# A layer loop on one core: zero, one or two expert groups a step by a table, small projections moved to the expert banks, convolution in two parts

### What does this kernel compute?

```python
h = _L0_tok_ref(x, ...)                      # 16 x 256 x 512, from a state space kernel
h = h + _L0_attn_ref(_layernorm(h), ...)     # a Mamba block, 16 sequences of 256 tokens
h = h + _L0_ffn_ref(_layernorm(h), ...)      # attention with 16 routed experts

# Mamba block, D=512, ED=1024, N=16 states, 4 taps, rank of dt 128
u = x * jax.lax.rsqrt(jnp.mean(x * x, axis=-1, keepdims=True)) * norm_w
xc, z = jnp.split(u @ W_in.T, 2, axis=-1)
xs = jax.nn.silu(conv(xc) + conv_b)
dt_lr, Bm, Cm = split(xs @ W_x.T)
dt = jax.nn.softplus(dt_lr @ W_dt.T + b_dt)
h_t = exp(dt_t * A) * h_(t-1) + dt_t * Bm_t * xs_t      # over 256 tokens
y_t = sum over n of h_t * Cm_t
out = (y + xs * D) * silu(z) @ W_out.T + x

# experts: q, k, v are sums over 16 experts, weighted by the routing
pe = jnp.einsum('nc,ech->neh', x, proj)
q = jnp.einsum('ne,neh->nh', w, pe)
```

### Which lines change?

A table, `PER_STEP`, says how many expert groups a step takes: 0, 1 or 2, still 32 a turn, in the same order. The other work of a turn moves to steps given by further tables: the output projection to steps 0 to 7, dt's low rank to 6, dt to 9 and 11, z to 10 to 17, x to 19 to 28, B and C to 21 and 25. The dt, B and C projections no longer use bank 1 of `ps_p` but the two expert banks `ps_q`, between groups, with waits for the adds before them and for the copies behind them. The six operations of a convolution part are done three in one step and three at the start of the next. The soft plus keeps its intermediate in dt's slot where it used `yg`. Where a step has two groups, the first is added ahead of the next scan. An expert's weights are asked for as soon as the expert two before it is done. Two of GpSimd's gate and start operations move one or two steps later. No arithmetic is added or left out.

```diff
+    PER_STEP = (0, 1, 2, 0, 1, 1, 0, 0, 1, 0, 1, 0, 1, 2, 2, 1, 1, 1, 1, 1, 0, 1, 1, 2, 1, 1, 2, 1, 2, 2, 1, 1)
+    OUT_AT = (0, 0, 3, 3, 4, 7, 7, 7)
+    SILU_AT = 4
+    FX_AT = 6
+    DT_AT = (9, 11)
+    ONE_AT = 13
+    CORR_AT = 18
+    Z_AT = (10, 10, 12, 12, 14, 15, 17, 17)
+    RES_AT = 6
+    XNORM_AT = 12
+    XN_AT = (12, 14)
+    XHI_AT = (14, 16)
+    XLO_AT = (14, 18)
+    NORM_AT = 13
+    U_AT = (18, 18)
+    LG_AT = 20
+    ROUTE_AT = 24
+    X_AT = (19, 21, 23, 27)
+    BC_AT = 21
+    CT_AT = 25
+    GATE_AT = 23
+    DTX_AT = (27, 28, 29, 29)
...
-        def group_at(b, s):
-
-            return (b - 1, s - QS) if s >= QS else (b - 2, s + GROUPS - QS)
+        def groups_at(b, s):
+
+            if s < 0:
+                b, s = b - 1, s + STEPS
+            m = b - 1 if s >= QS else b - 2
+            return [(m, first_group[s] + i) for i in range(PER_STEP[s])] if real(m) else []
+
+        def next_group(b, s):
+
+            t = s + 1
+            while PER_STEP[t % STEPS] == 0:
+                t += 1
+            b, t = b + t // STEPS, t % STEPS
+            return (b - 1 if t >= QS else b - 2), first_group[t]
+
+        def step_with_group(s):
+            return next(t for t in range(s + 1, STEPS) if PER_STEP[t])
+
+        BANK_FX = next_group(0, FX_AT)[1] % 2
+        BANK_DT = tuple((next_group(0, DT_AT[k // 2])[1] + k) % 2 for k in range(4))
+        BANK_BC = next_group(0, BC_AT)[1] % 2
+        BANK_CT = next_group(0, CT_AT)[1] % 2
+        AFTER_FX, AFTER_BC, AFTER_CT = (step_with_group(s) for s in (FX_AT, BC_AT, CT_AT))
+        AFTER_DT = tuple(step_with_group(s) for s in DT_AT)
+        THEN_DT = step_with_group(AFTER_DT[1])
+        assert sum(PER_STEP[DT_AT[0]:DT_AT[1] + 1]) == 1 and PER_STEP[AFTER_DT[1]] == 1 and not PER_STEP[FX_AT]
...
-                    if s % 2 == 0:
-                        m, g = group_at(b, (s + 2) % STEPS) if s + 2 < STEPS else (b - 1, STEPS - QS)
-                        if real(m):
-                            load_expert(m, g // TJ)
+                    if s == QS - 2 and real(b - 1):
+                        load_expert(b - 1, 0)
+                        load_expert(b - 1, 1)
+                    for m, g in groups_at(b, s):
+                        if g % TJ == TJ - 1 and g < GROUPS - TJ * 2:
+                            load_expert(m, g // TJ + 2)
...
-            def convolve(m, i):
-
-                dve.wait_ge(x_begun, DI * m + 2 * i + 2)
+            def convolve(m, i, part):
+
+                if part == 0:
+                    dve.wait_ge(x_begun, DI * m + 2 * i + 2)
                 done = CONV_OPS * m + CONV_OPS // 4 * i
-                for back in range(1, TAPS):
-                    for k in range(2):
-                        c = 2 * i + k
-                        if back > 1:
-                            dve.wait_ge(conv_step, done + 2 * (back - 2) + k + 1)
-                        V.scalar_tensor_tensor(t1[:, c, back:], ps_p[:, 0, k * T:(k + 1) * T - back],
-                                               conv_w[:, c, TAPS - 1 - back:TAPS - back], t1[:, c, back:],
-                                               ALU.mult, ALU.add).then_inc(conv_step, 1)
+                for n in range(3 * part, 3 * part + 3):
+                    back, c = n // 2 + 1, 2 * i + n % 2
+                    if back > 1:
+                        dve.wait_ge(conv_step, done + n - 1)
+                    V.scalar_tensor_tensor(t1[:, c, back:], ps_p[:, 0, n % 2 * T:(n % 2 + 1) * T - back],
+                                           conv_w[:, c, TAPS - 1 - back:TAPS - back], t1[:, c, back:],
+                                           ALU.mult, ALU.add).then_inc(conv_step, 1)
...
-            def soft_start(m):
+            def soft_start(m, slot):
 
                 dve.wait_ge(soft_exp, m + 1)
-                after(dve, out_filled, TJ * (m - 1))
-                after(dve, xn_filled, TJ * (m - 1))
-                V.tensor_scalar(yg[:], t1[:], 1.0, 1.0, ALU.add, ALU.subtract).then_inc(soft_one, 1)
+                V.tensor_scalar(dt[:, slot].rearrange("p i t -> p (i t)"), t1[:].rearrange("p i t -> p (i t)"),
+                                1.0, 1.0, ALU.add, ALU.subtract).then_inc(soft_one, 1)
 
...
+                    level = 3 * (s - ROUTE_AT) + 2
+                    routing = ROUTE_AT <= s and level < 16 and real(b - 1)
+                    ready = groups_at(b, s - 1)
+                    for i in range(4):
+                        if s == X_AT[i] + 3 and real(b + 2):
+                            convolve(b + 2, i, 1)
+                    for m, g in ready[:-1]:
+                        add(m, slot if s <= QS else 1 - slot, g)
                     if real(b):
                         scan(b, s)
-                    if 24 <= s < 28 and real(b - 1):
-                        choose(b - 1, 4 * (s - 24) + 2)
-                    m, g = group_at(b, s - 1) if s else (b - 2, STEPS - 1 - QS)
-                    if real(m):
+                    if routing:
+                        choose(b - 1, level)
...
-            def fill_dt_lr(m, part):
-                if part == 0:
-                    pe.wait_ge(xs_ready, DI * (m + 1))
-                    if real(m - 2):
-                        pe.wait_ge(h1_ready, TJ * (m - 1))
-                    elif real(m - 1):
-                        pe.wait_ge(dtxt_ready, 4 * m)
-                for i in range(part * HALF, (part + 1) * HALF):
-                    last = M(ps_p[:, 1, 0:T], w_x[:, i, 0:R], xs[:, i], start=(i == 0), stop=(i == DI - 1))
-                if part:
-                    last.then_inc(fx_filled, 1)
-
-            def fill_bc(m):
+            def fill_dt_lr(m, mg, ng):
+                pe.wait_ge(xs_ready, DI * (m + 1))
+                after(pe, ct_ready, m)
+                if real(mg):
+                    after(pe, added, GROUPS * mg + ng - 1)
+                for i in range(DI):
+                    last = M(ps_q[:, BANK_FX, 0:T], w_x[:, i, 0:R], xs[:, i], start=(i == 0), stop=(i == DI - 1))
+                last.then_inc(fx_filled, 1)
+
+            def fill_dt(m, k, mg, ng):
                 pe.wait_ge(dtlr_ready, m + 1)
+                if real(mg):
+                    after(pe, added, GROUPS * mg + ng - 1 + k % 2)
+                if k > 1:
+                    pe.wait_ge(soft_arg, 16 * m + 4 * (3 - k % 2 - 1))
+                for i in range(2):
+                    c = 2 * k + i
+                    last = M(ps_q[:, BANK_DT[k], i * T:(i + 1) * T], w_dt[:, c * P:(c + 1) * P], dt_lr[:], start=True, stop=True)
+                last.then_inc(dt_filled, 1)
+
+            def fill_bc(m, mg, ng):
+                pe.wait_ge(soft_arg, 16 * (m + 1))
+                if real(mg):
+                    after(pe, added, GROUPS * mg + ng - 1)
...
-                    m, g = group_at(b, s)
-                    if real(m):
+                    for i in range(4):
+                        if s == Z_AT[2 * i] and real(b):
+                            fill_z(b, slot, 2 * i)
+                        if s == Z_AT[2 * i + 1] and real(b):
+                            fill_z(b, slot, 2 * i + 1)
+                    if s == AFTER_FX and real(b + 1):
+                        pe.wait_ge(dtlr_ready, b + 2)
+                    if s == AFTER_DT[0] and real(b + 1):
+                        pe.wait_ge(soft_arg, 16 * (b + 1) + 4)
+                    if s == AFTER_DT[1] and real(b + 1):
+                        pe.wait_ge(soft_arg, 16 * (b + 1) + 12)
+                    if s == THEN_DT and real(b + 1):
+                        pe.wait_ge(soft_arg, 16 * (b + 2))
+                    if s == AFTER_BC and real(b + 1):
+                        pe.wait_ge(bc_ready, b + 2)
+                    if s == AFTER_CT and real(b + 1):
+                        pe.wait_ge(ct_ready, b + 2)
+                    for m, g in groups_at(b, s):
                         mix(m, 1 - slot if s >= QS else slot, g)
-                    if 1 <= s <= DI and real(b - 1):
-                        project_out(b - 1, s - 1)
-                    if s in (9, 10) and real(b + 1):
-                        fill_dt_lr(b + 1, s - 9)
-                    if s == 11 and real(b + 1):
-                        fill_bc(b + 1)
-                    if s == 12 and real(b + 1):
-                        turn_c(b + 1, 1 - slot)
-                    if 13 <= s < 17 and real(b + 1):
-                        fill_dt(b + 1, s - 13)
-                    if 11 <= s < 11 + DI and real(b):
-                        fill_z(b, slot, s - 11)
-                    if s in (17, 19) and real(b - 1):
-                        turn_x(b - 1, (s - 17) // 2)
-                    if s in (19, 20) and real(b + 2):
-                        fill_u(b + 2, s - 19)
-                    if s == 21 and real(b - 1):
+                    for i in range(DI):
+                        if s == OUT_AT[i] and real(b - 1):
+                            project_out(b - 1, i)
```

(193 more changed lines are left out.)

40 lines of the change are left out of this document (10 added, 30 removed).

### What does the profiler show before the change?

The page is one execution under the profiler, slowest core; times in us unless marked ns, Lnnn a source line. Parts: engine busy times, 40 slices in busy tenths (PEclk is TensorE's granted clock), DMA queues, the critical chain, the costliest instruction groups (busy, mean ns, idle before and its releaser), DMA issues. The chain is left out here.

```text
span 3670.9 us, 56362 instructions
## 1 busy us (share of the span) xinstructions
PE 3132.0 (85%) x17449; PEld 2732.9 (74%) x17449; DVE 2838.9 (77%) x3290; ACT 2368.7 (65%) x4689; POOL 1927.4 (53%) x1180
## 2 busy tenths in 40 slices
PE   2544666999998989999999999998989999869999
PEld 2533545888887878887888888888888787757777
DVE  8814998888888787978797878888897993257776
ACT  5616978677777777777777777777777770033332
POOL 0014667566657575756666566656674851023433
PEclk9766778999999989999999999999999999979999
DMA  1222851656565655666564656565655767721111
GB/s 42 65 78 93 274 184 64 215 178 235 191 225 192 220 189 207 218 215 209 187 231 178 233 180 234 182 227 192 233 199 183 249 242 270 261 91 63 47 63 53
DMA packets 234495, 650.48 MB, mean 177 GB/s; under 512 B 18784, under 2 KB 110176, under 8 KB 233568
## 3 DMA queue, kind: packets, MB, share of 16 engines
q1 hardware_dynamic: 234208, 646.98, 51.0%
HBM read 590.03 MB, written 56.89 MB: 176 GB/s over the span
## 5 line engine op out<-in xcount | busy, mean ns | idle before, releaser
L781 POOL TENSOR_TENSOR la_y<-la_y,la_z 128x1024 f32<-128x1024 f32 x512 | 1229.9, 2405 | 868.0 <-DVE la_z L1162 847.3
L1152 DVE TENSOR_TENSOR_SCAN la_ps_d<-la_da,la_ps_d 128x1024 f32<-128x1024 f32 x512 | 1171.4, 2288 | 237.0 <-PE la_ps_d L1355 196.8
L929 ACT ACTIVATE la_da<-la_dt,la_a 128x255 f32<-128x255 f32 x2048 | 867.6, 497 | 2.8 <-DVE la_ps_d L1152 2.2
L919 ACT ACTIVATE la_dts<-la_dtx_t,la_bc_tok 128x512 f32<-128x512 f32 x1024 | 680.9, 715 | 135.0 <-PE la_ps_d L1355 117.5
L1355 PE MATMUL la_ps_d<-la_ident,la_dts 128*128 128x128 f32 x4096 | 579.5, 288 | 156.7 <-DVE la_z L1162 127.5
L1355 PEld LDWEIGHTS la_ps_d<-la_ident,la_dts 128*128 128x128 f32 x4096 | 510.1, 150 | 268.8 <-issue 183.3
L1379 PE MATMUL la_ps_p<-la_u_t,la_ring 128*128 128x256 f32 x2048 | 548.1, 416 | 104.7 <-DVE la_t L1190 100.9
L1162 DVE TENSOR_TENSOR la_z<-la_ps_d,la_c_all 128x1024 f32<-128x1024 f32 x512 | 621.2, 1213 | 8.6 <-POOL la_y L781 2.1
L1379 PEld LDWEIGHTS la_ps_p<-la_u_t,la_ring 128*128 128x128 f32 x2048 | 417.6, 209 | 179.1 <-DVE la_t L1190 61.7
L1370 PE MATMUL la_ps_q<-la_e_hi,la_x_hi 128*128 128x384 f32 x2048 | 500.6, 367 | 37.0 <-DMA la_e_lo<-wlo_scratch 32.5
L1370 PE MATMUL la_ps_q<-la_e_lo,la_x_hi 128*128 128x384 f32 x2048 | 457.2, 345 | 0.0
(11 more groups left out here) (258 smaller groups left out, 3649.3 us busy)
## 6 DMA issues: line engine op xcount, KB each, us to landing
la_e_hi<-whi_scratch SPq DMA_DIRECT2D x256, 768.0 KB, 5.1
la_e_lo<-wlo_scratch SPq DMA_DIRECT2D x256, 768.0 KB, 6.7
la_ring<-in_w_in SPq DMA_DIRECT2D x128, 512.0 KB, 3.8
la_c_all<-c_scratch SPq DMA_DIRECT2D x128, 256.0 KB, 4.3
la_ring<-in_w_out SPq DMA_DIRECT2D x64, 512.0 KB, 4.0
la_qkv<-in_w_qkv SPq DMA_DIRECT2D x32, 384.0 KB, 4.6
whi_scratch<-la_e_hi SPq DMA_DIRECT2D x32, 384.0 KB, 2.4
wlo_scratch<-la_e_lo SPq DMA_DIRECT2D x32, 384.0 KB, 3.4
```

What stands on the lines that cost most here:

```text
L781: G.tensor_tensor(y[:, ch], y[:, ch], z[:, s % 2], ALU.add).then_inc(y_added, 1)
L919: A.activation(dts[:, t % 2, j], dtx_t[:, j, half * HP:(half + 1) * HP], ACT.Copy, scale=bc_tok[:, slot, j, n:n + 1]).then_inc(dts_ready, 1)
L929: A.activation(da[:, t % DA_SLOTS, i, 1:T], dt[:, slot, c, 1:T], ACT.Exp, scale=a_w[:, c, n:n + 1])\
L1152: V.tensor_tensor_scan(ps_d[:, s % 2], da[:, s % DA_SLOTS].rearrange("p i t -> p (i t)"), ps_d[:, s % 2], 0.0, ALU.mult, ALU.add).then_inc ...
```

### How fast was the old version?

| | us |
|---|---|
| median of 3 runs | 3673.83 |
| the profiled execution: its own time | 3672.64 |
| its span in the profile | 3670.9 |
| TensorE matmul (PE) busy | 3132.0 (85%) |
| VectorE (DVE) busy | 2838.9 (77%) |
| ScalarE (ACT) busy | 2368.7 (65%) |
| GpSimd (POOL) busy | 1927.4 (53%) |
| mean granted TensorE clock | 0.923 of full speed |

### What happened to the run time?

The kernel now needs 5.9% less time.

The kernel takes 3462.57 us after the change (four runs, 3450.84 to 3467.77) against 3677.34 us before: 0.9409 of the time, 95% interval 0.9389 to 0.9429. By the medians that is 215 us less. The forecast was 3580 us, with 3500 to 3670 as its range, so the direction was right and the gain more than twice the forecast one.

The account below looks back on a forecast made before the run. The prediction took TensorE to bound the layer stage: 7 us a turn won, less 1 us of new waits, is 6 us times 16 turns, 95 us off, giving 3580 us, range 3500 to 3670.

Parts of the forecast that it names:

- What bounds the stage: Layer stage: TensorE bounds it, with about 12.4 us of a turn idle, the only time to win besides the clock.
- The clock: TensorE's clock in the layer stage: at 0.95 to 0.97 it has little left to give.
- The wait for the product with C: TensorE waiting for VectorE, where VectorE also has convolution and routing: 4.8 us a turn, taken as halved.
- the pause for which no releaser is shown: TensorE waiting for nothing that is shown: 1.6 us a turn, halved together with the product's 4.8 us.
- The wait for the convolution: TensorE before x projections: 3.9 us a turn, taken as gone, as the split gives about a step of TensorE work between.
- The table: Double groups at steps 23, 26, 28 and 29 beside VectorE's convolution and routing, none where projections fill the step.
- New waits at the handovers of the expert banks and in steps 0 to 11: A loss of 1 us a turn; steps 0 to 11 hold only eight groups, so VectorE sets the pace there.
- The way to end slower: Six handovers (dt's rank, dt, B, C) each stall TensorE 2.3 us: 14 us a turn, 3785 us; slower had chance 0.17.
- The count of turns: The net gain of 6 us a turn was multiplied by 16 turns, giving 95 us off.

### Why the gain was more than twice the forecast

**The main cause.** TensorE sets the time of most of the layer stage. Before the change other engines stopped it twice a turn, for 4.05 us and for 3.3 to 4.7 us, and its matmuls ran at half clock behind these stops; after it both are gone. Idle time of a turn fell from 11.7 to 1.9 us, and the busy time of the same matmuls from 160.4 to 153.1 us as the mean granted clock rose from about 0.95 to 1.00. That a gap costs both was shown by putting one back: a wait of 4.4 us in each turn of the changed kernel cost 6.9 us a turn, and the kernel took 3549.3 instead of 3462.6 us. Two parts of the change account for most of it: the soft plus that no longer needs x's buffer, with the scratch of the convolution freed earlier (83 us of 217 when put into the kernel before), and the table of groups (96 us lost when it is made almost even in the kernel after).

**What bounds the stage: right, but for one stretch.** The prediction named TensorE and about 12.4 us of idle time a turn. It is 11.7. From the soft plus to the second x projection, though, a chain over VectorE, GpSimd and ScalarE set the time: with 32 repeated transposes put into TensorE's gap there, the kernel before took 1.0003 of its time. Of the idle time 9.8 us a turn went, where the forecast had 6.

**The clock: the term that failed most.** The prediction said that a clock of 0.95 to 0.97 has little left to give, and entered 0. It gave some 7 us a turn of 17, the 7.3 us by which the busy time fell. A mean of 0.95 was not a level of the chip but an average of two, 1.2 and 2.4 GHz: a drive of eight transposes took 1.04 us normally and 1.94 us behind an idle time of 4.05 us. "the default state is throttled, and activity releases the throttle" is how the Trainium skill puts it (TensorE: Matmul & The Clock Gate, Part 1, What's actually happening), with the same two levels; the slow drives behind the long gaps here agree.

**The wait for the product with C: mis-sized and laid to the wrong place.** The prediction put it into the steps where VectorE has convolution and routing besides, and halved it together with the pause for which no releaser is shown, from 6.4 us a turn. The two are about 1.2 us after the change (15.3 us in 2000 us). One piece of 4.05 us a turn was nearly the whole wait (40.5 of 42.0 us in ten turns), and it began elsewhere: the soft plus wrote into a buffer that still held x until TensorE had turned it, so VectorE, which works in order, stood for 6.8 us, and the product came late. The row with that wait (88.8 us of VectorE, 13 times) has no part in the prediction. With the soft plus alone moved to dt's slot the kernel took 3612.8 instead of 3679.3 us; the 4.05 us waits were gone and the mean clock was 0.99, but shorter waits kept TensorE idle for 6.0% of the time, against 6.8% before. With the scratch of the convolution freed earlier as well it took 3596.2 us.

**The wait for the convolution: right in size, wrong in reason.** All 3.9 us a turn went. The prediction credited the split; with the two parts together again the changed kernel took 3450.6 us, no longer than with them apart, so the split is not what did it. The convolution's input waited for the soft plus on GpSimd (40.0 us in 12 waits of ScalarE before, none listed when the scratch was freed earlier). That is only part of it, as TensorE then still waited 34.8 of 49.1 us for the convolution. The table is not the rest: made almost even in the changed kernel, it left 4.9 us. Whether the wider spread of the x projections over the steps is, was not tried alone.

**The table: right in kind.** With an almost even table in its place the changed kernel took 3558.6 us, so it gives 96 us when the soft plus is already out of the way. The table, taken from the kernel after, and the soft plus with the freed scratch, put into the kernel before (83 us), make 179 of the 217 us between 3679.3 and 3462.6; the rest lies in the parts that were not tried one by one, and in what they do together.

**New waits at the handovers of the expert banks and in steps 0 to 11: right in size.** Forecast 1 us a turn; at the handovers TensorE shows one of 0.6 us a turn (7.5 us, 12 times), and its waits for the product are another 0.4 (4.9 us). These steps hold seven groups by the table, not the eight that the prediction counted. The way to end slower, six stalls of 2.3 us, did not come about.

**The count of turns: too high.** The prediction multiplied by 16. Between the profiled spans lie 208.6 us, 12.2 times the 17.1 us of a steady turn. This made the forecast gain larger, and by luck hid part of the missing clock term.

### What carries over to other kernels?

Read the granted clock of the bottleneck beside its idle time: where TensorE sets the time, an idle time of about 4 us must be priced with the slow matmuls behind it, here 6.9 us for 4.4. Follow a long wait of an in-order engine that is not the bottleneck to the wait that it causes next: VectorE's 6.8 us for a shared buffer came back as TensorE's 4.05 us. Then check that no other chain sets the time at the same place: work that merely filled one gap left the kernel at 1.0003 of its time, and with the longest gap gone (the soft plus moved alone) shorter waits took most of its place.

### What did the runs show of the hardware?

A faster clock need not save time: with the gap before it filled (36 transposes in 4.12 us where four had been), the drive took 1.07 instead of 1.94 us, and the time stayed at 3680.8 us.

The granted clock also fell where the profile shows no idle time of TensorE. In the changed kernel, at 757.3 us, the projection of B and C (32 matmuls of 32 columns) takes 4.13 us; the granted clock is 0.50 from 760.3 to 766.9 us, and the next eight matmuls, of another projection, take 3.76 instead of 1.97 us. This happened behind three of these projections from 700 to 2450 us, and not behind the one at 1072.6 us, whose next eight took 1.97 us. The kernel before has it three times as well (at 722.4 us, for one: 3.62 us for the next eight).

Once in two turns TensorE, VectorE and ScalarE pause together with no releaser shown, before and after (TensorE 3.85 us before, then a drive of 1.94 us; 2.47 us after, then one of 1.06 us). It recurs with the period of the loop's body, which holds two turns; whether the jump back causes it was not tried.
